# Attention scores as two row tiles of 64 contraction rows

## The edit

The two sequences' scores of a pair are made at the place of the first S. The contraction is cut in two row tiles of 64 rows, eight heads each: tile r (rows 64 r to 64 r + 63) multiplies the keys of one sequence by a block diagonal of four blocks and writes 256 columns of bank r, for both sequences in turn. qd so has half the columns. The mask product is made once for each bank from the rows of that tile, the bias product for each bank and sequence. Scores of a bank are now heads of both sequences, so W's output columns follow another order.

```diff
...
-        eye_bf = sb("eye_bf", [S, 2, S], BF16)
+        eye_bf = sb("eye_bf", [P, 2, S], BF16)
...
-        col_of = sb("col_of", [P, HALF])
+        col_of = sb("col_of", [P, QUAR])
...
-        mask_t = sb("mask_t", [S, S], BF16)
+        mask_t = sb("mask_t", [P, S], BF16)
...
-        qd = sbs("qd", [P, HALF, T])
+        qd = sbs("qd", [P, QUAR, T])
...
                     r = slice(2 * DK * j, 2 * DK * (j + 1))
                     c = slice(2 * P if k in SPREAD else 0, T)
-                    sp.dma_start(qd[k % 2][r, j, c], qt[k % 2][r, c]).then_inc(qd_in[k % 2].sem, 16)
+                    sp.dma_start(qd[k % 2][r, j % QUAR, c], qt[k % 2][r, c]).then_inc(qd_in[k % 2].sem, 16)
 
...
                 pool.wait_ge(*out_of(it, ("q", s, a)))
                 pool.wait_ge(*done(it, scored, 2 * NPAIR * (k - 1)))
-                pool.tensor_tensor(out=qd[k % 2][:, :, c], in0=qt[k % 2][:, c].unsqueeze(1).broadcast_to([P, HALF, P]),
-                                 in1=col_of[:, :].unsqueeze(2).broadcast_to([P, HALF, P]), op=MUL)\
+                pool.tensor_tensor(out=qd[k % 2][:, :, c], in0=qt[k % 2][:, c].unsqueeze(1).broadcast_to([P, QUAR, P]),
+                                 in1=col_of[:, :].unsqueeze(2).broadcast_to([P, QUAR, P]), op=MUL)\
                     .then_inc(qd_second.sem, 1)
...
             dve.memset(ones_row[:, :], 1.0).then_inc(dve_cst.sem, 1)
             dve.wait_ge(pool_cst.sem, POOL_CST)
-            for gg in range(2):
-                dve.tensor_copy(eye_bf[:, gg, :], ident[0:S, 0:S]).then_inc(dve_cst.sem, 1)
+            for half in (slice(0, S), slice(S, P)):
+                for gg in range(2):
+                    dve.tensor_copy(eye_bf[half, gg, :], ident[half, half]).then_inc(dve_cst.sem, 1)
             dve.tensor_copy(perm_q.rearrange("p (j g d) -> p g j d", g=2, d=DK),
...
             dve.tensor_reduce(half_of[:, :], by_8[:, :].rearrange("p (j g) -> p g j", g=2), axis=AX.X, op=ADD)\
                 .then_inc(dve_cst.sem, 1)
-            dve.tensor_reduce(col_of[:, :], by_8[:, :].rearrange("p (j g) -> p j g", g=2), axis=AX.X, op=ADD)\
+            dve.tensor_reduce(col_of[:, :], by_8[:, :].rearrange("p (r j g) -> p j r g", r=2, g=2), axis=AX.XY, op=ADD)\
                 .then_inc(dve_cst.sem, 1)
 
             dve.wait_ge(mask_in.sem, 16)
             dve.tensor_scalar(m_open[:, :], m_int[:, :], 0.0, None, ALU.not_equal).then_inc(dve_cst.sem, 1)
-            dve.wait_ge(dve_cst.sem, 9)
+            dve.wait_ge(dve_cst.sem, 11)
             dve.tensor_reduce(q_open[:, :], m_open[:, :], axis=AX.X, op=ALU.max).then_inc(dve_cst.sem, 1)
-            dve.wait_ge(dve_cst.sem, 10)
+            dve.wait_ge(dve_cst.sem, 12)
             dve.tensor_scalar(q_diag[:, :], ident[0:S, 0:S], q_open[:, 0:1], None, MUL).then_inc(dve_cst.sem, 1)
...
                         .then_inc(dve_cst.sem, 1)
             dve.wait_ge(pe_cst.sem, 1)
-            dve.tensor_scalar(mask_t[:, :], psG[0:S, 0:S], 1.0, -MASKED, SUB, MUL).then_inc(dve_cst.sem, 1)
+            for half in (slice(0, S), slice(S, P)):
+                dve.tensor_scalar(mask_t[half, :], psG[0:S, 0:S], 1.0, -MASKED, SUB, MUL).then_inc(dve_cst.sem, 1)
             dve.wait_ge(pe_cst.sem, 3)
...
                 dve.wait_ge(*out_of(it, ("q", s, a)))
                 dve.wait_ge(*done(it, scored, 2 * NPAIR * (k - 1)))
-                dve.tensor_tensor(out=qd[k % 2][:, :, c], in0=qt[k % 2][:, c].unsqueeze(1).broadcast_to([P, HALF, P]),
-                                 in1=col_of[:, :].unsqueeze(2).broadcast_to([P, HALF, P]), op=MUL)\
+                dve.tensor_tensor(out=qd[k % 2][:, :, c], in0=qt[k % 2][:, c].unsqueeze(1).broadcast_to([P, QUAR, P]),
+                                 in1=col_of[:, :].unsqueeze(2).broadcast_to([P, QUAR, P]), op=MUL)\
                     .then_inc(qd_first.sem, 1)
...
                     for b in shared:
                         pe.wait_ge(*done(it, copied[b], at.get(b, 0)))
                     pe.wait_ge(*done(it, normed, 2 * (n - NSLOT + 1)))
-                b = 2 * i + c
-                dst = psS[n % NSLOT][:, 512 * c:512 * c + 512]
-                last = pe.matmul(dst, kst[k % 2][:, b, :, :].rearrange("p g k -> p (g k)"),
-                                 qd[k % 2][:, :, S * b:S * b + S], start=True, stop=a > 1)
+                if c == 1:
+                    return
+                slot, last = psS[n % NSLOT], None
+                for e in range(2):
+                    b = 2 * i + e
+                    for r in range(2):
+                        rows = slice(64 * r, 64 * r + 64)
+                        last = pe.matmul(slot[:, 512 * r + 256 * e:512 * r + 256 * e + 256],
+                                         kst[k % 2][rows, b, :, :].rearrange("p g k -> p (g k)"),
+                                         qd[k % 2][rows, :, S * b:S * b + S], start=e == 0, stop=a > 1 and e == 1,
+                                         skip_group_check=True)
+                        if a > 1 and e == 1:
+                            last.then_inc(scored.sem, 1)
                 if a == 0:
-                    last = pe.matmul(dst, eye_bf[:, :, :].rearrange("p g k -> p (g k)"),
-                                     mask_t[:, :].unsqueeze(1).broadcast_to([S, HALF, S]), start=False, stop=True)
+                    for r in range(2):
+                        rows = slice(64 * r, 64 * r + 64)
+                        pe.matmul(slot[:, 512 * r:512 * r + 512], eye_bf[rows, :, :].rearrange("p g k -> p (g k)"),
+                                  mask_t[rows, :].unsqueeze(1).broadcast_to([S, HALF, S]), start=False, stop=True,
+                                  skip_group_check=True).then_inc(scored.sem, 1)
                 if a == 1:
-                    last = pe.matmul(dst, pm_bias[s][:, b, :, :].rearrange("p g k -> p (g k)"), ones_row[:, :],
-                                     start=False, stop=True)
-                last.then_inc(scored.sem, 1)
+                    for r in range(2):
+                        for e in range(2):
+                            last = pe.matmul(slot[:, 512 * r + 256 * e:512 * r + 256 * e + 256],
+                                             pm_bias[s][:, 2 * i + e, :, :].rearrange("p g k -> p (g k)"),
+                                             ones_row[:, 0:256], start=False, stop=True, skip_group_check=True)
+                        last.then_inc(scored.sem, 1)
 
...
                 pe.wait_ge(*done(it, exped, n + 1))
                 for c in range(2):
                     for t in range(NJJ):
-                        last = pe.matmul(psS[n % NSLOT][:, VB * c + 36 * t:VB * c + 36 * t + 36],
+                        o = VB * (t // 2) + 36 * (2 * c + t % 2)
+                        last = pe.matmul(psS[n % NSLOT][:, o:o + 36],
                                          pr[:, n % 2, c, P * t:P * t + P],
-                                         vb[k % 3][:, 2 * i + c, :, 2 * t:2 * t + 2, :]
+                                         vb[k % 3][:, 2 * i + t // 2, :, 4 * c + 2 * (t % 2):4 * c + 2 * (t % 2) + 2, :]
                                          .rearrange("p g j v -> p g (j v)"), start=True, stop=True)
...
```

More of the change, by code:

```diff
@@ L22 @@
 HALF = H // 2
+QUAR = HALF // 2
 NJJ = HALF // 2
@@ L43 @@
 POOL_CST = 8 + NS + 3 + 4 + 2 * 3 + 4 + 4 + 2 + 2
-DVE_CST = 23 + NA + 1
+DVE_CST = 26 + NA + 1
 GENERAL = [f"G{i}" for i in range(7 - 2 * NSLOT)]
@@ L1092, in _ @@
             uses = step_uses
-            pe.wait_ge(dve_cst.sem, 11)
+            pe.wait_ge(dve_cst.sem, 13)
             pe.wait_ge(pool_cst.sem, POOL_CST)
@@ L1100, in _ @@
                 .then_inc(pe_cst.sem, 1)
-            pe.wait_ge(dve_cst.sem, 20)
+            pe.wait_ge(dve_cst.sem, 23)
             pe.matmul(psG[:, :], perm_o, raw[:, 2, :, :].rearrange("p a n -> p (a n)"), start=True, stop=True)\
```

## The program it belongs to

```python
q = _linear(xq, wq, bq).reshape(b, sq, N_HEADS, D_K).transpose(0, 2, 1, 3)
k = _linear(xkv, wk, bk).reshape(b, sk, N_HEADS, D_K).transpose(0, 2, 1, 3)
v = _linear(xkv, wv, bv).reshape(b, sk, N_HEADS, D_K).transpose(0, 2, 1, 3)
scores = jnp.einsum('bhqd,bhkd->bhqk', q, k) / math.sqrt(D_K)
if mask is not None:
    scores = jnp.where(mask == 0, NEG, scores)
attn = jax.nn.softmax(scores, axis=-1)
out = jnp.einsum('bhqk,bhkd->bhqd', attn, v)
...
sa = _mha(x, x, sa_wq, ..., causal_mask)
x = _layernorm(x + sa, g1, b1)
ca = _mha(x, encoder_output, ca_wq, ..., padding_mask)
x = _layernorm(x + ca, g2, b2)
h = jax.nn.relu(_linear(x, ff_w1, ff_b1))
...
scores = jnp.einsum('mbhtk,mbhsk->mbhts', q, kk) / jnp.sqrt(jnp.float32(KD))
attn = jax.nn.softmax(scores, axis=-1)
```

## Baseline

| what | before |
|---|---|
| time, median of 3 runs (lowest to highest) | 1521.37 us (1520.53 to 1522.27) |
| span of the profiled execution | 1515.0 us |
| TensorE products (PE), busy | 1303.5 us, 86% |
| TensorE weight loads (PEld), busy | 771.2 us, 51% |
| VectorE (DVE), busy | 913.4 us, 60% |
| ScalarE (ACT), busy | 498.9 us, 33% |
| GpSimd (POOL), busy | 314.6 us, 21% |
| chain that ended last: TensorE, VectorE, issue | 57%, 20%, 14% |
| of it the score products | 13% |
| granted TensorE clock, 692.0 to 700.4 us | 0.97 of full |
| granted TensorE clock, 700.4 to 709.2 us | 0.50 of full |

### Profiler output for the unedited kernel

The page is one execution under the profiler, slowest core; times in us unless marked ns, Lnnn a source line. Parts: engine busy times, 40 slices in busy tenths (PEclk is TensorE's granted clock), DMA queues, the critical chain, the costliest instruction groups (busy, mean ns, idle before and its releaser), DMA issues.

```text
span 1515.0 us, 20694 instructions
## 1 busy us (share of the span) xinstructions
PE 1303.5 (86%) x6063; PEld 771.2 (51%) x6063; DVE 913.4 (60%) x2528; ACT 498.9 (33%) x879; POOL 314.6 (21%) x292
## 2 busy tenths in 40 slices
PE   1889988988898897888988998898889999788898
PEld 0444455555554454554654445545555445545566
DVE  1566656775567636876566555676556654577653
ACT  0333233334342233333433223333434213333252
POOL 4123222110123213111022222211112321221100
PEclk9999798899999779898999669888999967989899
DMA  4100001000100001000000000100010000010000
GB/s 131 36 8 4 4 8 32 8 8 1 37 8 4 5 1 35 12 8 1 15 23 8 4 4 8 32 8 8 1 37 8 4 4 1 12 28 15 1 1 14
DMA packets 33896, 22.17 MB, mean 15 GB/s; under 512 B 9200, under 2 KB 29424, under 8 KB 33776
## 3 DMA queue, kind: packets, MB, share of 16 engines
q1 hardware_dynamic: 33776, 20.70, 5.3%
HBM read 11.51 MB, written 2.36 MB: 9 GB/s over the span
## 4 chain that ended last, share of the span: by engine, by line
PE 57%; DVE 20%; issue 14%; POOL 3%; SPq 2%; ACT 2%; DMA 1%; DVEq 0%; POOLq 0%; ACTq 0%
PE psS L1174 13%; PE psS L1205 10%; DVE rmax L924 4%; PE psS L1263 4%; PE psS L1193 4%; PE psS L1269 4%; DVE tr L919 3%; PE psT L1217 3%; PE psG L1149 2%; PE psS L1244 2%; PE psG L1226 2%; DVE on L954 2%; PE psT L1188 2%; PE psS L1180 2%; DVE rd L949 2%
## 5 line engine op out<-in xcount | busy, mean ns | idle before, releaser
L1174 PE MATMUL psS<-qd,kst 128*128 128x512 f32 x512 | 330.8, 733 | 16.4 <-DVE qd L932 6.3
L1205 PEld LDWEIGHTS psS<-vb,pr 128*128 128x128 f32 x2048 | 270.7, 210 | 51.5 <-issue 28.2
L625 POOL TENSOR_TENSOR dd<-heads_eq,m 64x512 bf16<-64x512 bf16 x128 | 132.6, 1036 | 758.6 <-DVE m L942 758.6
L919 DVE STREAM_TRANSPOSE tr<-psS 128x512 f32<-128x512 f32 x256 | 183.2, 716 | 157.4 <-PE psS L1180 71.8
L1205 PE MATMUL psS<-vb,pr 128*128 128x36 f32 x2048 | 272.5, 293 | 4.0 <-ACT pr L711 3.8
L722 ACT ACTIVATE o<-psT 64x128 f32<-64x128 f32 x256 | 68.8, 269 | 500.3 <-PE psT L1217 497.2
L924 DVE TENSOR_REDUCE rmax<-tr 128x32 f32<-128x1024 f32 x128 | 156.1, 1220 | 4.4
L711 ACT ACTIVATE pr<-psS 128x1024 f32<-128x1024 f32 x128 | 131.1, 1025 | 27.0 <-PE psS L1193 25.0
L1069 DVE SCALAR_TENSOR_TENSOR acc<-psS,wsel,acc 128x128 f32<-128x128 f32 x252 | 70.8, 344 | 103.1 <-PE psS L1269 103.0
L1269 PEld LDWEIGHTS psS<-e,eht 128*128 128x128 f32 x1008 | 120.9, 193 | 22.6 <-issue 21.0
L1174 PEld LDWEIGHTS psS<-qd,kst 128*128 128x128 f32 x512 | 90.3, 219 | 65.3 <-issue 50.7
(11 more groups left out here) (171 smaller groups left out, 1421.4 us busy)
## 6 DMA issues: line engine op xcount, KB each, us to landing
qd<-qt SPq DMA_DIRECT2D x160, 32.0 KB, 2.0
xt<-in_x SPq DMA_DIRECT2D x9, 256.0 KB, 3.1
ct<-in_ctx SPq DMA_DIRECT2D x9, 256.0 KB, 3.4
pm_int<-in_mask_Bx1x1xS_if SPq DMA_DIRECT2D x9, 256.0 KB, 3.6
out<-acc SPq DMA_DIRECT2D x9, 256.0 KB, 2.3
qd<-qt SPq DMA_DIRECT2D x96, 16.0 KB, 1.8
e<-in_L_ffn_fw SPq DMA_DIRECT2D x1, 1024.0 KB, 5.8
w<-in_L_xattn_ff_w SPq DMA_DIRECT2D x2, 256.0 KB, 5.0
```

The costliest lines, as they stand in the source:

```text
L625: pool.tensor_tensor(out=dd[:, n % 2, :].rearrange("p (c q) -> p c q", q=32), in0=heads_eq[:, :].unsqueeze(2).broadcast_to([64, 16, 32]), ...
L919: dve.transpose(tr[:, 512 * c:512 * c + 512], psS[n % NSLOT][:, 512 * c:512 * c + 512])\
L1174: last = pe.matmul(dst, kst[k % 2][:, b, :, :].rearrange("p g k -> p (g k)"), qd[k % 2][:, :, S * b:S * b + S], start=True, stop=a > 1)
L1205: last = pe.matmul(psS[n % NSLOT][:, VB * c + 36 * t:VB * c + 36 * t + 36], pr[:, n % 2, c, P * t:P * t + P], vb[k % 3][:, 2 * i + c, :, 2 ...
```

## A guess before measuring

It took TensorE to bound the attention periods where the change acts: 44 us gained, an estimated 8 us more, some 6 us taken back by a lower clock, sum -46 us, so 1475 us, range 1435 to 1530.

## Timing with the edit

Slower: a run takes 5.3% more time than it did.

| what | before | after |
|---|---|---|
| time, median | 1521.82 us | 1607.66 us |
| ratio to before, 95% interval | | 1.0528, 1.0469 to 1.0587 |
| span of the profiled execution | 1515.0 us | 1600.8 us |
| mean granted TensorE clock in it | 0.886 | 0.750 |
| TensorE products, busy | 1303.5 us | 1377.8 us |

Each profile is of one run, up to 1.7% from its kernel's median time, and a clock given alone is that run's.

What follows compares the result with a forecast made beforehand.

Steps and rivals of the forecast that it cites:

- The two row tiles overlap, in five steps instead of eight.: Score products of a pair: overlapping row tiles cut eight passes to five steps, 1.08 us at full clock instead of 1.72.
- The rival way to a slower kernel: Score products ahead of H: row tiles don't overlap, W still waits 1.02 us, giving 1570 us; slower had chance 0.22.
- At most 0.7 us to win behind H, 0.2 to 0.4 us lost ahead of O: Per pair: W's products start up to 0.7 us sooner; the longer block costs 0.2 us at full clock, 0.4 at half.
- 44 us had been forecast: Attention periods: 81 pairs gain 0.7 us each, less 0.2 us in half of all pairs: 57 - 13 = 44 us.
- Nothing is won in 47 of 128 pairs, where W already waits for the exponential.: Behind H: W already waits for the exponential 47 times of 128, so only 81 pairs were counted as gaining.
- the same sum: Attention periods: pairs that gain times 0.7 us, less 13 us lost ahead of O; forecast with 81 pairs.
- Overlapping mask products and smaller query spreads give 8 us more.: Mask products overlapping in 32 pairs and query spreads of half the size: an estimated 8 us more gain.
- A lower clock from a less busy TensorE takes back some 6 us.: TensorE's clock: less busy, it runs at a lower clock, which takes back some 6 us of the gain.
- Moving all score work ahead of O and H costs only 0.2 to 0.4 us a pair.: Ahead of O: the longer score block costs 0.2 us at full clock and 0.4 us at half.

## Looking back

### Why the prediction was wrong

The main cause of the slowdown is TensorE's granted clock. In the 120 attention periods (each from the H of one pair of sequences, the product that subtracts the maxima, to the H of the next) 731 us ran at half clock (1.2 GHz), against 290 us before; the periods took 1070 us in all, against 986 us. What half clock costs is an estimate: three places of the loop had periods at either clock before, 6.49 us on average at full and 9.80 us at half, so 0.34 of a half-clock microsecond is lost. 441 us more at half clock cost about 149 us by that; the periods grew by 84 us, so the change itself saved some 65 us, as its shorter products should.

That products over fewer rows lower the clock, though TensorE stands still no more than before, is shown by one edit to the kernel before: with the score products over 64 rows instead of 128, as many, as long and in the same places, the kernel took 1885.96 us (ratio 1.2403) at a clock of 0.639 in the profiled run, with TensorE busy 94% of the span instead of 86%. (That kernel leaves out the scores of half the heads.) The change does two things of which either costs clock. It makes all score products at one place: with full-height products moved there and nothing else changed, 466 us of the periods ran at half clock, 176 us more than before. And it makes them tiles of 64 rows side by side, which at the same place brings the other 265 us, although the products of W (exponentials times values) waited no longer for the exponential (39.7 us against 45.5 us). Whether in the change the clock answers to the half height of each product or to the half length of the score work isn't shown: no run has tiles at one place without the overlap.

In the other direction, the changed kernel with 112 full-height products more, of no use to anyone, took no longer than without them (1574.87 to 1611.07 us against 1602.47 to 1629.02 us): the clock was 0.808 to 0.840 instead of 0.735 to 0.752, and in the profiled run W alone became 66 us shorter. These products stood where TensorE waits for the exponential, so this run doesn't tell their height from the filled wait. The zero blocks that the change took out of the products were useless for the result, but with full-height products over them the clock had stayed higher: the same result from tiles one behind the other, at the two places and with the length of before, took 1876.47 us at a clock of 0.643.

Point by point:

- *The two row tiles overlap, in five steps instead of eight.* Right, and better than forecast: the eight passes of a pair took 2.08 us at half clock, where four passes of twice the columns took 2.07 + 1.91 us, a factor of 1.9, so four steps. The Trainium skill, TensorEngine Tiling (Array Packing), section Key Properties, says that different tiles execute weight loads and products in parallel; the trace agrees by that pair of numbers. The rival way to a slower kernel, tiles that don't overlap, was wrong as a mechanism and close in size by chance (1570 us).
- *At most 0.7 us to win behind H, 0.2 to 0.4 us lost ahead of O, the product that transposes the result.* Right at equal clock: in one period that ran at half clock in both kernels, from H to W 2.83 us became 2.15 us, and from the start of T's product, which stands ahead of the scores, to O's 2.17 us became 2.35 us. Over the places of the loop that have periods at the same clock in both kernels, a period became 0.50 us shorter on average at full clock (8 places, from 0.10 us longer to 1.35 us shorter) and 0.67 us at half (6 places), so 60 to 80 us over 120 periods; 44 us had been forecast.
- *Nothing is won in 47 of 128 pairs, where W already waits for the exponential.* A misreading: the 47 are 38 waits of W's weight loads and 9 of its products. The period that the forecast took as its example has such a wait of a weight load (0.69 us), and yet W's stream of products began only behind the second score product. With 9 pairs left out instead of 47, the same sum gives 119 times 0.7 us less 13 us, some 70 us. The lines of the kernel before:

```profile
PEld psS L1205 <- ACT pr L711: 21.9, 38, 1.6
PE psS L1205 <- ACT pr L711: 3.8, 9, 0.7
...
702.64 0.29 PEld L1205 LDWEIGHTS psS<-vb,pr 128*128 128x128 f32 x1 [0.69 <-ACT pr L711]
```

- *Overlapping mask products and smaller query spreads give 8 us more.* No row stood behind this term, and no run shows it by itself; the busy time of the mask products fell from 25.4 us to 16.3 us.
- *A lower clock from a less busy TensorE takes back some 6 us.* This is the step that failed: the sign was right, the size is about 149 us by the estimate above. It had been taken without any row, and the half-clock period that the sum itself used (one score product in 1.91 us instead of two in 1.72 us) already showed what a period at the lower clock costs. Nor was TensorE less busy by the records: its products took 86% of the span before and after.
- *Moving all score work ahead of O and H costs only 0.2 to 0.4 us a pair.* Its price in clock was left out. Moving both full-height products there, without any tile, took 1595.81 us (ratio 1.0461): W's products and weight loads then waited 120.7 us for the exponential instead of 25.7 us (111.9 us in the change), and half-clock time rose by 176 us. So the place alone nearly gives the measured slowdown, and the tiles on top of it, with half the score time, gained nothing. But the place isn't all that spoils the tiles: with the overlapped tiles spread over the two old places the kernel took 1709.93 us at a clock of 0.692 to 0.712, though part of that is a wait for the transposes (61.9 us) which that edit added. Why full-height products do better apart and overlapped tiles better together stays open.

### What to carry to other kernels

When TensorE shows stretches at half clock before a change, price a period at either clock from the trace, and ask of each removed product what it does to the share of half-clock time, before counting its busy time as gain. A useless half of an array (zero blocks) isn't free to remove: in this kernel half-height products of the same length moved the clock from 0.886 to 0.639. Judge such a change by the busy time of an untouched group (here W, the products of exponentials and values, 272.5 to 357.3 us): if it grows with the same count and shape, the clock has changed.

### What the runs showed of the hardware

- Products over 64 rows in the places and with the columns of products over 128 rows kept the granted clock at 0.50 in a stretch where TensorE was busy for 153.33 of 153.80 us. Being busy by the records didn't bring the clock back.
- Passes of two row tiles overlapped in full: 2.08 us for eight passes of 256 columns at half clock, also where the program issues both products of one tile ahead of the other tile's (2.09 us). In these two the order of issue made no difference to the overlap.
- Work added to TensorE can cost no time: with 167 us of products more, the changed kernel took 1574.87 to 1611.07 us instead of 1602.47 to 1629.02 us.
